# One vision-transformer layer with routed experts on one core: the expert loop's element-wise work moved between engines, and its 40-row matmuls made 128 rows high

## The edit

The gate's clamp on VectorE and the Sigmoid on ScalarE become one ScalarE function, `Gelu_apprx_sigmoid`, that reads the gate from PSUM; the clamp is then put on its output. The routing score is no longer copied out of PSUM by ScalarE and multiplied on GpSimd: VectorE clamps and multiplies it straight from PSUM. GpSimd's two products fall away, and it takes the remainder `hid_lo` of all but the last two units from VectorE. The router's two Sigmoids become one Tanh and two small VectorE operations. The lags of the stages are shorter. The tiles `route_st`, `sel_sb`, `bd_hi` and `bd_lo` grow from 40 to 128 rows, of which 88 are zero. The Sqrt of the first part's norm moves behind the loop.

```diff
-        bd_hi = sb(ctx, "bd_hi", [40, D], F32R)
-        bd_lo = sb(ctx, "bd_lo", [40, D], F32R)
+        bd_hi = sb(ctx, "bd_hi", [P, D], F32R)
+        bd_lo = sb(ctx, "bd_lo", [P, D], F32R)
...
-        route_st = sb(ctx, "route_st", [40, PADDED], F32R)
-        sel_sb = sb(ctx, "sel_sb", [40, FT * P], F32R)
+        route_st = sb(ctx, "route_st", [P, PADDED], F32R)
+        sel_sb = sb(ctx, "sel_sb", [P, FT * P], F32R)
...
-        HIDDEN = (4, 4, (8, 13, 18))
-        LO = (5, 5, (9, 14, 19))
-        DOWN = (6, 6, (10, 15, 20))
+        HIDDEN = (2, 2, (8, 16))
+        ROUND = (3, 3, (9, 17))
+        DOWN = (4, 4, (10, 18))
...
             for c in range(CHUNKS):
+                if c == 1:
+                    pool.memset(sel_sb[:].bitcast(F32), 0.0).then_inc(sel_zero, 1)
...
-            for u, (part, t) in enumerate(units):
-                n = part_range(part)[1]
+            for u in range(UNITS - LO_ON_DVE):
+                n = part_range(units[u][0])[1]
                 r = u % RING
-                pool.wait_ge(sig_done, u + 1)
-                pool.wait_ge(spread_done, u + 1)
+                pool.wait_ge(hid_hi_done, u + 1)
                 if u >= RING:
-                    pool.wait_ge(glu_done, u - RING + 1)
-                pool.tensor_tensor(sig_w[:, r, 0:n], sig[:, r, 0:n], spread[:, r, 0:n], ALU.mult)\
-                    .then_inc(sigw_done, 1)
...
-                pool.tensor_tensor(glu[:, r, 0:n], sig_w[:, r, 0:n], gate[:, u % GU_RING, 0:n], ALU.mult)\
-                    .then_inc(glu_done, 1)
+                    pool.wait_ge(down_ps, tiles_down(u - RING))
+                pool.tensor_tensor(hid_lo[:, r, 0:n], hid[:, r, 0:n], hid_hi[:, r, 0:n].bitcast(F32),
+                                   ALU.subtract).then_inc(hid_lo_done, 1)
...
-                    act.activation(share[:, k, a:b], gap[:, a:b], ACT.Sigmoid, scale=sign).then_inc(share_done, 1)
+                act.activation(lean[:, a:b], gap[:, a:b], ACT.Tanh, scale=0.5).then_inc(lean_done, 1)
...
-                    act.wait_ge(gate_done, u + 1)
+                    act.wait_ge(gate_ps, u + 1)
                     if u >= RING:
-                        act.wait_ge(sigw_done, u - RING + 1)
-                    act.activation(sig[:, u % RING, 0:n], gate[:, u % GU_RING, 0:n], ACT.Sigmoid, scale=ALPHA)\
-                        .then_inc(sig_done, 1)
+                        act.wait_ge(gluw_done, u - RING + 1)
+                    act.activation(glu[:, u % RING, 0:n], bank[GATE_BANK[u % 2]][:, 0:n], ACT.Gelu_apprx_sigmoid,
+                                   bias=sm[:, COL["bg"][0] + t:COL["bg"][0] + t + 1]).then_inc(glu_done, 1)
...
-                    act.activation(spread[:, v % RING, 0:n], bank[spread_bank(v)][:, 0:n], ACT.Copy)\
-                        .then_inc(spread_done, 1)
...
-                        act.activation(std[:, 0:2], mv[:, 0:2, 1], ACT.Sqrt, bias=eps[:]).then_inc(std2_done, 1)
+                for v in due(u, ROUND):
                     hidden_hi(v)
...
+            act.wait_ge(mv2_done, 2)
+            act.activation(std[:, 0:2], mv[:, 0:2, 1], ACT.Sqrt, bias=eps[:]).then_inc(std2_done, 1)
...
-                dve.tensor_scalar(gate[:, r, 0:n], bank[GATE_BANK[u % 2]][:, 0:n],
-                                  sm[:, COL["bg"][0] + t:COL["bg"][0] + t + 1], LIMIT, ALU.add, ALU.min)\
-                    .then_inc(gate_done, 1)
...
+                dve.wait_ge(glu_done, u + 1)
+                dve.wait_ge(spread_ps, u + 1)
...
+                dve.scalar_tensor_tensor(out=glu_w[:, r, 0:n], in0=glu[:, r, 0:n], scalar=GLU_LIMIT,
+                                         in1=bank[spread_bank(u)][:, 0:n], op0=ALU.min, op1=ALU.mult)\
+                    .then_inc(gluw_done, 1)
...
-                for which, done, used in ((0, gate_ps, gate_done), (1, up_ps, up_done)):
+                for which, done, used in ((0, gate_ps, glu_done), (1, up_ps, up_done)):
...
-                    pe.wait_ge(spread_done, before[-1] + 1)
+                    pe.wait_ge(gluw_done, before[-1] + 1)
```

More of the change, by code:

```diff
@@ L17 @@
+import math
 from contextlib import ExitStack
@@ L61 @@
 ATT_SCALE = 0.25
-ALPHA, LIMIT, EPS = 1.702, 7.0, 1e-5
+LIMIT, EPS = 7.0, 1e-5
+GLU_LIMIT = LIMIT / (1.0 + math.exp(-1.702 * LIMIT))
 MASKED = -1e37
@@ L117, in build_program @@
         gap = sb(ctx, "gap", [P, TILES])
+        lean = sb(ctx, "lean", [P, TILES])
         share = sb(ctx, "share", [P, 2, TILES])
@@ L168, in build_program @@
             NMAX = part_range(1)[1]
[L169 to L174, removed]
+            RING = 5
+            up = sb(att, "up", [P, RING, NMAX])
         glu = sb(ctx, "glu", [P, RING, NMAX])
+        glu_w = sb(ctx, "glu_w", [P, RING, NMAX])
         hid = sb(ctx, "hid", [P, RING, NMAX])
@@ L217, in build_program @@
         spread_ps, gate_ps, up_ps = sem("spread_ps"), sem("gate_ps"), sem("up_ps")
-        spread_done, gate_done, up_done, sig_done = (
-            sem(n) for n in ("spread_done", "gate_done", "up_done", "sig_done"))
-        sigw_done, glu_done, hid_done = sem("sigw_done"), sem("glu_done"), sem("hid_done")
+        up_done, glu_done, gluw_done, hid_done = (
+            sem(n) for n in ("up_done", "glu_done", "gluw_done", "hid_done"))
+        sel_zero, lean_done, last_lo_done = sem("sel_zero"), sem("lean_done"), sem("last_lo_done")
         hid_hi_done, hid_lo_done, down_ps = sem("hid_hi_done"), sem("hid_lo_done"), sem("down_ps")
@@ L245, in due @@
             return range(upto(u - 1), upto(u))
-        GLU_ON_DVE = 2
+        LO_ON_DVE = 2
         LAST_STEP = UNITS + DOWN[0] - len(DOWN[2])
@@ L373, in _ @@
             pool.wait_ge(sel_in, 16)
-            pool.tensor_scalar(sel_sb[:], sel_raw[:], 1.0, 1.0, ALU.mult, ALU.mult).then_inc(sel_done, 1)
+            pool.wait_ge(sel_zero, 1)
+            pool.tensor_scalar(sel_sb[0:40, :], sel_raw[:], 1.0, 1.0, ALU.mult, ALU.mult).then_inc(sel_done, 1)
             pool.memset(ctx_t[:, :, TOKENS:PADDED], 0.0).then_inc(pool_zero, 1)
@@ L447, in shares @@
                 act.wait_ge(router, 6 * part + 5)
-                for k, sign in ((0, 1.0), (1, -1.0)):
-                    act.activation(share[:, k, a:b], gap[:, a:b], ACT.Sigmoid, scale=sign).then_inc(share_done, 1)
+                act.activation(lean[:, a:b], gap[:, a:b], ACT.Tanh, scale=0.5).then_inc(lean_done, 1)
             def route_rounded(part):
@@ L561, in _ @@
                     route_rounded(1)
[L562 to L566, removed]
-                    act.activation(spread[:, v % RING, 0:n], bank[spread_bank(v)][:, 0:n], ACT.Copy)\
-                        .then_inc(spread_done, 1)
-                for v in due(u, HIDDEN):
-                    if v == UNITS - 2:
-                        act.wait_ge(mv2_done, 2)
-                        act.activation(std[:, 0:2], mv[:, 0:2, 1], ACT.Sqrt, bias=eps[:]).then_inc(std2_done, 1)
+                for v in due(u, ROUND):
                     hidden_hi(v)
@@ L650, in _ @@
             dve.tensor_copy(wr_sb[:, :, 0], wr).then_inc(prep_done, 1)
-            dve.tensor_copy(bd_hi[:], col("bd", 40)).then_inc(prep_done, 1)
+            dve.tensor_copy(bd_hi[:], col("bd")).then_inc(prep_done, 1)
             dve.wait_ge(prep_done, PREP)
             dve.tensor_tensor(wr_sb[:, :, 1], wr, wr_sb[:, :, 0].bitcast(F32), ALU.subtract).then_inc(prep_done, 1)
-            dve.tensor_tensor(bd_lo[:], col("bd", 40), bd_hi[:].bitcast(F32), ALU.subtract)\
+            dve.tensor_tensor(bd_lo[:], col("bd"), bd_hi[:].bitcast(F32), ALU.subtract)\
                 .then_inc(prep_done, 1)
@@ L798, in share_out @@
                 dve.wait_ge(route_done, 3 * part + 1)
+                dve.wait_ge(lean_done, part + 1)
+                for k, sign in ((0, 0.5), (1, -0.5)):
+                    dve.tensor_scalar(share[:, k, a:b], lean[:, a:b], sign, 0.5, ALU.mult, ALU.add)\
+                        .then_inc(share_done, 1)
                 dve.wait_ge(share_done, 2 * part + 2)
@@ L814, in route_rests, with ups @@
                     .then_inc(route_lo_done, 1)
-            def gates(u):
+            def ups(u):
                 part, t = units[u]
                 n = part_range(part)[1]
[L820 to L823, removed]
-                dve.tensor_scalar(gate[:, r, 0:n], bank[GATE_BANK[u % 2]][:, 0:n],
-                                  sm[:, COL["bg"][0] + t:COL["bg"][0] + t + 1], LIMIT, ALU.add, ALU.min)\
-                    .then_inc(gate_done, 1)
+                r = u % RING
                 dve.wait_ge(up_ps, u + 1)
-                if u >= GU_RING:
-                    dve.wait_ge(hid_done, u - GU_RING + 1)
+                if u >= RING:
+                    dve.wait_ge(hid_done, u - RING + 1)
                 dve.tensor_scalar(up[:, r, 0:n], bank[UP_BANK[u % 2]][:, 0:n], bu1[:, t:t + 1], LIMIT + 1.0,
@@ L836, in hidden @@
                 r = u % RING
-                if u >= UNITS - GLU_ON_DVE:
-                    dve.wait_ge(sigw_done, u + 1)
```

(30 more changed lines are left out.)

## The program it belongs to

```python
logits = hidden @ Wr + br
topk_vals, topk_idx = top_k(logits, 2)
router_scores = softmax(topk_vals)
gu = minimum(einsum('bsh,ehf->bsef', hidden, Wgu) + bgu, 7.0)
gate, up = gu[..., :192], maximum(gu[..., 192:], -7.0)
activated = (up + 1.0) * gate * sigmoid(1.702 * gate)
down = einsum('bsei,eih->bseh', activated, Wd) + bd
output = sum(take_along_axis(down, topk_idx) * router_scores)
```

## The kernel as it stood

| | before |
|---|---|
| time, median of 3 runs | 145.42 us (144.07 to 146.08) |
| span of the profiled execution | 143.9 us |
| TensorE matmul busy (PE) | 128.1 us, 89% |
| TensorE weight load busy (PEld) | 112.0 us, 78% |
| VectorE busy (DVE) | 110.7 us, 77% |
| GpSimd busy (POOL) | 96.7 us, 67% |
| ScalarE busy (ACT) | 68.8 us, 48% |
| loop over the experts | about 71 to 138 us of the span |

### Profiler output for the unedited kernel

How to read it: one execution, slowest core, us unless ns; L and a number is a source line. 1 busy time by engine, 2 the same in 40 slices (tenths; PEclk the granted TensorE clock), 3 DMA queues, 4 the chain that set the end, 5 groups by cost and what they waited for, 6 DMA issues and landing times.

```text
span 143.9 us, 2794 instructions
## 1 busy us (share of the span) xinstructions
PE 128.1 (89%) x955; PEld 112.0 (78%) x955; DVE 110.7 (77%) x273; ACT 68.8 (48%) x156; POOL 96.7 (67%) x103
## 2 busy tenths in 40 slices
PE   6885999408999999999999999999999999999950
PEld 2474999308999999889888888988887888887750
DVE  6494699995697648777869769998985599566972
ACT  4381267030646737784666344346632544335711
POOL 8499999994299858849057848945776757754200
PEclk9999999995699999999999999999999999999995
DMA  4999500032124342300000000000000000000012
GB/s 110 362 404 338 220 5 2 0 100 40 60 58 147 103 117 90 100 0 5 0 0 0 7 0 0 0 0 5 0 0 0 0 5 5 0 0 0 0 55 72
DMA packets 4159, 8.66 MB, mean 60 GB/s; under 512 B 442, under 2 KB 1418, under 8 KB 4146
## 3 DMA queue, kind: packets, MB, share of 16 engines
q1 hardware_dynamic: 4146, 8.50, 18.3%
HBM read 8.04 MB, written 0.45 MB: 59 GB/s over the span
## 4 chain that ended last, share of the span: by engine, by line
PE 63%; DVE 19%; POOL 5%; issue 5%; DMA 3%; SPq 1%; DVEq 1%; ACT 1%; POOLq 0%
PE bank L1130 19%; PE bank L1173 12%; PE bank L1046 5%; PE bank L1030 5%; PE bank L1153 4%; PE bank L1071 3%; DMA we_raw<-w_emb 3%; DVE keys L662 2%; PE bank L1057 2%; POOL we_sb L346 2%; DVE hid_lo L856 2%; PE bank L1025 2%; PE bank L1081 2%; POOL we_sb L348 2%; POOL we_sb L343 2%
## 5 line engine op out<-in xcount | busy, mean ns | idle before, releaser
L415 POOL TENSOR_TENSOR sig_w<-sig,spread 128x256 f32<-128x256 f32 (+1 forms) x24 | 23.5, 980 | 22.5 <-DVE hid L847 9.6
L386 POOL TENSOR_TENSOR experts_lo<-stage,experts_hi 128x704 fp32r<-128x704 f32 x12 | 23.7, 1980 | 2.3 <-ACT experts_hi L479 2.1
L556 ACT ACTIVATE sig<-gate 128x256 f32<-128x256 f32 (+1 forms) x24 | 10.8, 451 | 25.3 <-DVE gate L824 25.1
L422 POOL TENSOR_TENSOR glu<-sig_w,gate 128x256 f32<-128x256 f32 (+1 forms) x22 | 18.8, 854 | 1.7
L824 DVE TENSOR_SCALAR gate<-bank,sm 128x256 f32<-128x256 f32 (+1 forms) x24 | 12.5, 520 | 9.4 <-PE bank L1130 9.3
L1173 PE MATMUL bank<-experts_hi,hid_hi 128*128 128x192 f32 (+1 forms) x60 | 18.0, 301 | 0.6 <-DVE hid_lo L856 0.6
L1173 PE MATMUL bank<-experts_lo,hid_hi 128*128 128x192 f32 (+1 forms) x60 | 16.2, 270 | 0.0
L1173 PE MATMUL bank<-experts_hi,hid_lo 128*128 128x192 f32 (+1 forms) x60 | 16.2, 270 | 0.0
L856 DVE TENSOR_TENSOR hid_lo<-hid,hid_hi 128x256 fp32r<-128x256 f32 (+1 forms) x24 | 15.9, 674 | 0.1
L1130 PE MATMUL bank<-h_ahi,experts_hi 128*128 128x256 f32 (+1 forms) x48 | 15.5, 324 | 0.0
L1130 PE MATMUL bank<-h_alo,experts_hi 128*128 128x256 f32 (+1 forms) x48 | 14.4, 300 | 0.0
(11 more groups left out here) (162 smaller groups left out, 359.2 us busy)
## 6 DMA issues: line engine op xcount, KB each, us to landing
stage<-w_experts SPq DMA_DIRECT2D x12, 352.0 KB, 3.1
x_raw<-x_t SPq DMA_DIRECT2D x6, 296.0 KB, 5.1
we_raw<-w_emb SPq DMA_DIRECT2D x1, 480.0 KB, 4.3
wqk_raw<-w_qk SPq DMA_DIRECT2D x1, 384.0 KB, 6.2
out<-result SPq DMA_DIRECT2D x2, 192.0 KB, 2.0
sm<-small SPq DMA_DIRECT2D x1, 271.5 KB, 6.4
sel_raw<-sel SPq DMA_DIRECT2D x1, 240.0 KB
wv_raw<-w_v SPq DMA_DIRECT2D x1, 192.0 KB, 6.7
```

What stands on the lines that cost most here:

```text
L386: pool.tensor_tensor(experts_lo[:, lot, cols], stage[:, k % STAGES, :], experts_hi[:, lot, cols].bitcast(F32), ALU.subtract).then_inc(spli ...
L415: pool.tensor_tensor(sig_w[:, r, 0:n], sig[:, r, 0:n], spread[:, r, 0:n], ALU.mult)\
L422: pool.tensor_tensor(glu[:, r, 0:n], sig_w[:, r, 0:n], gate[:, u % GU_RING, 0:n], ALU.mult)\
L556: act.activation(sig[:, u % RING, 0:n], gate[:, u % GU_RING, 0:n], ACT.Sigmoid, scale=ALPHA)\
```

## A guess before measuring

The prediction took TensorE to bound the expert loop: 145.4 us less 10.6 us (9.1 routing, 1.5 bias) gives 134.8 us, and a 0.7 us charge makes 135.5 us, with 133.2 to 138.5 us holding it 8 times in 10.

## On the chip

Change in run time: -5.1%.

The changed kernel took 137.47 us (median; 137.31 to 137.65) against 145.75 us before (144.07 to 146.62): a ratio of 0.9492, 95% interval 0.942 to 0.9563.

What follows compares the result with a forecast made beforehand.

Steps and rivals of the forecast that it cites:

- The bound and the cause: Expert loop: TensorE bounds it, and idles of 0.21 and 0.17 us at each routing matmul come from changing 40 to 128 rows.
- The sum: TensorE's expert loop: 128 rows throughout save 9.1 us at routing and 1.5 us at bias matmuls, together 10.6 us.
- The bias term: Five pairs of bias matmuls: 128 rows save about 0.3 us a pair, 1.5 us in all.
- The routing term: Routing matmuls in the expert loop: both idles vanish with 128 rows, 24 passes x 0.38 us = 9.1 us.
- The charge of 0.7 us for everything else: Added time for shorter lags, crowded VectorE and the Sqrt's table load, net of a shorter last chain: 0.7 us.
- last chain: End of the kernel: a shorter last chain offsets part of the 0.7 us charge; no size of its own.
- shorter lags: Expert loop: lags fall from six passes to four, and to two at the end; part of the 0.7 us charge.
- a crowded VectorE around the tenth pass: Around the tenth pass, hidden product and next part's choice crowd VectorE; part of the 0.7 us charge.
- the Sqrt's table load in the tail: Kernel's tail: the first Sqrt's table load moves there; part of the 0.7 us charge.
- The way to slower: Loop: idle not from rows, nothing saved, TensorE waits some 0.4 us in ten passes; about 149 us, slower-by-over-2% chance 0.02.

## Looking back

### Why the direction and the cause were right and the size was 2 us off

The prediction was 135.5 us with 133.2 to 138.5 as its range, and the kernel took 137.47 us, down from 145.75 us. The main cause of the gain is the row count of the routing matmuls and of the bias matmuls (ten matmuls that start the accumulators with the experts' down biases). With only those matmuls put back on 40 rows the changed kernel took 146.95 us, so the rest of the change has no gain without them.

**The bound and the cause were right.** The prediction said that TensorE bounds the loop, and that the idle of 0.21 us before each 40-row weight load and of 0.17 us before the next 128-row load comes from the change of rows. With 128 rows both idles are gone and a pass of the second part lasts 2.62 us (2.65 us forecast, 3.02 us before). With 40 rows put back they return at 0.20 and 0.17 us. In the first part the two idles are only 0.13 us each, and a pass still costs 0.39 us more; the 40-row matmul there starts together with its weight load instead of 0.12 us behind it, so the idle alone does not give the price. The Trainium skill's page "TensorEngine Tiling (Array Packing)", under "Key Properties", says that a change of the tiling mode drains TensorE. The idles look like such a drain, but this kernel asks for no tiling, and no run here shows that 40 rows are a mode of their own.

**The sum was 1.3 us too large.** It took 24 passes x 0.38 us = 9.1 us for the routing matmuls and 1.5 us for the bias, 10.6 us in all. Measured between the changed kernel with these matmuls on 40 and on 128 rows, the loop (from the first gate matmul to the last up matmul) differs by 9.32 us: 7.8 us for routing and 1.5 us for the bias. The bias term was right. The routing term counted passes in which the switch was not a cost of its own: in the two passes where bias matmuls follow the routing matmul, 40 rows stand next to 40 rows and the price was already in the bias term; the last routing matmul stands behind the last up matmul, and the stretch from there to the last down matmul lasted 4.52 us with either row count; and of the remaining 21 passes three give 0.2 to 0.3 us, 0.37 us on average.

**The charge of 0.7 us for everything else was too small by 0.3 us, and put in part in the wrong places.** The spans of the two profiled executions differ by 8.3 us, so beside the 9.32 us of the rows the rest of the change cost 1.0 us net. With the 1.3 us above, and the kernel before at 145.75 in place of 145.4 us, that is the whole 2 us. That the charge came so near is in part luck: the costs below stand against a last chain that the prediction did not size. The prediction named shorter lags, a crowded VectorE around the tenth pass, and the Sqrt's table load in the tail. TensorE did not wait around the tenth pass. What came:

- 0.8 us at the start of the loop. The Tanh of the router and the gated unit each had a load of ScalarE's function tables of 1.28 us, and TensorE's third pass waited for the first gated unit. The prediction did not count the second load.
- 1.1 us at the end, from the Sqrt's table load, which was named. The last chain got shorter by 1.75 us against it (6.27 to 4.52 us from the last up matmul to the last down matmul).
- 1.4 us ahead of the loop, which the prediction did not look at. Making the bias tiles with 128 rows let a GpSimd subtraction go ahead of VectorE's key products: one product took 1.77 us in place of 0.36 us, and the first score matmul waited 7.36 us in place of 5.94 us. With the taller copies alone the kernel before showed the same. Between the two profiled executions the stretch ahead of the loop differs by 0.77 us only; that stretch took 67.02 and 66.30 us in two executions of the kernel before, and 67.56 to 68.47 us in six with the taller copies.

With one gated unit ahead of the Tanh and the Sqrt put between the last two roundings, the kernel took 135.54 us: the two table loads were worth 1.9 us together. The Trainium skill's page "ScalarE: Activation LUTs", under "Table sets", advises batching activations by their set of tables; the trace agrees, since the order of two functions decided between one load and two. The same page of the Trainium skill, under "What ACT_TABLE_LOAD costs", adds a drain of about 1.4 us to each load; here the next activation starts 0.01 to 0.02 us after the load's 1.28 us, and the measurement decides.

**The element-wise rework mattered more than the prediction said.** The prediction held the other engines to be well below TensorE's pass after the change, which was right: VectorE waits 13.4 us for TensorE's up matmuls in the changed kernel. It did not say that the old work would not have fitted. With the rows alone, and the old element-wise work, the kernel took 140.39 us, and TensorE's weight loads waited 3.9 us for VectorE's remainder (2.65 us of it in the loop), in place of 1.3 us in the kernel before. So the rework, shorter lags included, is worth 2.9 us with 128 rows, 2.2 us of it in the loop; which part of it counts was not tested. With the matmuls on 40 rows it brought nothing: that kernel took 146.95 us against 145.41 us for the kernel before in the same comparison. About 1.2 of these 1.5 us lie ahead of the loop, where it has the taller bias tiles too, so that they are not the price of the rework.

**The way to slower** (the idle not of the rows, and TensorE waiting for the shorter pipeline) did not come: TensorE's matmuls wait 0.3 us for `hid_lo` in the whole changed kernel.

### What to carry to other kernels

When a matmul with few rows stands among matmuls of 128 rows, look at the idle before its weight load and before the next one, and at the length of the pass (0.26 us of idle stood for 0.39 us in the first part here): zero rows that keep one height were worth 0.37 us a place here. Count such switches by places where the height really changes, not by instructions. After speeding up the bounding engine, check which engine's work fitted only because of its idle time, and look over the whole kernel for side effects of taller tiles and newly ordered activation functions.

### What the runs showed of the hardware that was not expected

VectorE's key products and a GpSimd subtraction, both between SBUF tiles, took turns by the traces. In the kernel before the GpSimd operation, 1.68 us in the median, stretched to 5.27 us and ended 1.5 us after the last of twelve key products, which kept their 0.36 us; in the changed kernel it took 1.86 us, and one key product stretched from 0.36 to 1.77 us:

```profile
28.87 5.27 POOL L386 TENSOR_TENSOR experts_lo<-stage,experts_hi 128x704 fp32r<-128x704 f32 x1
```

```profile
28.47 1.86 POOL L389 TENSOR_TENSOR experts_lo<-stage,experts_hi 128x704 fp32r<-128x704 f32 x1
28.73 1.77 DVE L648 TENSOR_SCALAR keys<-all_keys,sm 128x296 f32<-128x296 f32 x1
```

The first line is of the kernel before, the other two of the changed kernel. The Trainium skill's page "SBUF — State Buffer", under "Who interferes with whom", describes one pair of ports that VectorE and GpSimd hold in turn for a whole instruction; the traces agree that one waits while the other works, though in the kernel before the wait went on through twelve instructions. Which engine went first changed with the height, 40 or 128 rows, of the two short VectorE operations ahead (0.33 and 0.34 us for the copy and the remainder, at either height). What hands over the turn is not shown.
